# A decoder block on one core: probabilities times values in fp16 parts, and flat tables of turns

## The edit

Probabilities and values are each kept as a high and a low fp16 part, and each head's product is three fp16 matmuls that add in PSUM (high by high, high by low, low by high) instead of one in fp32. ScalarE's copies give the high parts (the probabilities times 1024, which the division by the sum takes out again); VectorE gets five new pieces for each row, pl0 to pl3 and vl, that compute the low parts from PSUM. The attended product now waits for VectorE's piece, and so does the bank of the transposed probabilities. The order of the pieces is no longer made by a step and an offset: each engine, the queue of SyncE as well, has one flat list "name:row" from the first piece of the first row to the last of the last. ScalarE's router logits wait for the exponentials of two rows earlier. In the expert stage the wait for the low part of a tile's input is put on the first matmul instead of ahead of it.

```diff
+PS = 1024.0
...
-ORDER = {n: [(p.split(":")[0], int(p.split(":")[1])) for p in pieces.split()] for n, pieces in {
-    "PE": "px:5 ga1:5 v:2 sc01:2 up0:5 sc23:2 up1:5 pt0:2 cv0:3 Th0:5 pt1:2 at0:2 cv1:3 cv2:3 t5:4 pt2:2 Th1:5 "
-          "at1:2 pt3:2 qk:1 at2:2 at3:2 ro:4 ga0:4 t2:2 cv3:3 t1:0 wo:2 dn:5 t4:3 Tq:1 t3:2 Tk:1 ",
...
-PREPARE = {(2,4): (2,), (2,14): (3,), (2,24): (4,), (3,6): (5,), (3,10): (6,), (3,16): (7,), (3,20): (8,),
...
+TURNS = {
+    "PE":
+        "t1:0 idle7:18 qk:0 idle7:8 idle7:12 Tq:0 Tk:0 t1:1 v:0 sc01:0 sc23:0 pt0:0 pt1:0 pt2:0 idle0:3 at0:0 at1:0 pt3:0 "
+        "qk:1 at2:0 at3:0 t2:0 idle0:5 wo:0 idle0:4 idle0:8 Tq:1 t1:2 t3:0 Tk:1 v:1 sc01:1 sc23:1 cv0:0 pt0:1 pt1:1 at0:1 "
+        "cv1:0 pt2:1 at1:1 pt3:1 cv2:0 qk:2 at2:1 at3:1 cv3:0 t2:1 wo:1 t4:0 Tq:2 Tk:2 t3:1 t1:3 v:2 sc01:2 sc23:2 pt0:2 "
+        "cv0:1 pt1:2 cv1:1 at0:2 at1:2 t5:0 cv2:1 pt2:2 pt3:2 qk:3 at2:2 at3:2 ro:0 ga0:0 t2:2 cv3:1 wo:2 t4:1 t1:4 Tq:3 "
...
+        "Tk:3 t3:2 px:0 ga1:0 v:3 sc01:3 up0:0 up1:0 sc23:3 pt0:3 pt1:3 Th0:0 cv0:2 cv1:2 at0:3 at1:3 t5:1 pt2:3 pt3:3 "
+        "Th1:0 qk:4 cv2:2 at2:3 at3:3 ga0:1 t2:3 ro:1 cv3:2 wo:3 dn:0 t4:2 t3:3 Tq:4 Tk:4 px:1 t1:5 v:4 ga1:1 sc01:4 "
...
+    "DVE":
+        "st1:0 ag1:0 ve1:0 nr1:0 unit:0 bias:0 lo1:0 unit:1 st1:1 ag1:1 ve1:1 nr1:1 rc:0 st1:2 rsum:0 ag1:2 ve1:2 "
+        "copies:0 tql:0 nr1:2 tkl:0 unit:2 unit:3 vl:0 mx0:0 mx1:0 mx2:0 mx3:0 unit:4 lo1:1 pl0:0 pl1:0 unit:5 pl2:0 "
+        "pl3:0 skip:0 rcp:0 on:0 rc:1 lo2:0 rsum:1 r1:0 st2:0 ag2:0 ve2:0 tql:1 tkl:1 nr2:0 unit:6 unit:7 route:0 st1:3 "
...
-        v_sb = ring("v_ones", 2, [P, HEADS, HD + 1])
+        v_hl = [ring(f"v_ones_{n}", 2, [P, HEADS, HD + 1], F16) for n in ("hi", "lo")]
         mx = ring("row_neg_max", 2, [P, QUADS, QUADS])
         sm = ring("probs", 2, [P, QUADS, P])
-        pT = ring("probs_t", 2, [P, QUADS, P])
+        pT = [ring(f"probs_t_{n}", 2, [P, QUADS, P], F16) for n in ("hi", "lo")]
...
-        qk_biased, v_done = signal("qk_copied"), signal("v_copied")
+        qk_biased, v_hi, v_done = signal("qk_copied"), signal("v_hi"), signal("v_copied")
...
-        probs_T, pT_done = signal("probs_transposed", 4), signal("probs_t_copied", 4)
+        probs_T, pT_hi, pT_done = signal("probs_transposed", 4), signal("probs_t_hi", 4), signal("probs_t_copied", 4)
...
                         h = 8 * (g // 2) + 2 * s + g % 2
-                        last = nc.tensor.matmul(bank("av")[:, h * (HD + 1):(h + 1) * (HD + 1)], pT[g % 2][:, s, :],
-                                                v_sb[row % 2][:, h, :], start=True, stop=True, skip_group_check=True)
+                        for a, b, first, end in products(True, True):
+                            last = nc.tensor.matmul(bank("av")[:, h * (HD + 1):(h + 1) * (HD + 1)], pT[a][g % 2][:, s, :],
+                                                    v_hl[b][row % 2][:, h, :], start=first, stop=end, skip_group_check=True)
                     last.then_inc(attended.sem, 1)
...
-            first_rows = {(0, "t1"): (18, 7), (1, "qk"): (8, 7), (1, "t1"): (12, 7), (2, "sc23"): (3, 0), (2, "at3"): (5, 0),
-                          (2, "t1"): (4, 0), (2, "wo"): (8, 0)}
             pe.wait_ge(s_filled, 3)
             keep_busy(8, 7)
             pe.wait_ge(s_ident, 16)
-            for s in range(DRAIN_FROM):
-                for name, behind in ORDER["PE"]:
-                    if 0 <= s - behind < NB:
-                        pieces[name](s - behind)
-                    if (s, name) in first_rows:
-                        keep_busy(*first_rows[(s, name)])
-            for name, row in DRAIN["PE"]:
+            for name, row in turns("PE"):
+                if name in ("idle7", "idle0"):
+                    keep_busy(row, int(name[-1]))
+                    continue
                 pieces[name](row)
...
-                t_xlo.wait(pe, t)
...
                         last = nc.tensor.matmul(psum[2 + t % 2][:, 0:2 * INTER], bxT[a][t % 2][:, kc, :],
                                                 egu[b][:, bass.ds(e, 1), kc, :].rearrange("p a n -> p (a n)"),
                                                 start=first, stop=end)
+                        if kc == 0 and first:
+                            last.wait_op(t_xlo.sem, t + 1, "sem-ge")
...
-                nc.scalar.activation(v_sb[row % 2][:, :, 0:HD], bank("v")[:, 0:E].rearrange("p (h d) -> p h d", d=HD),
-                                     ACT.Copy, scale=1.0 / WS).then_inc(v_done.sem, 1)
+                nc.scalar.activation(v_hl[0][row % 2][:, :, 0:HD], bank("v")[:, 0:E].rearrange("p (h d) -> p h d", d=HD),
+                                     ACT.Copy, scale=1.0 / WS).then_inc(v_hi.sem, 1)
...
-                    nc.scalar.activation(pT[g % 2][:].rearrange("p s n -> p (s n)"), bank(f"pt{g}")[:], ACT.Copy)\
-                        .then_inc(pT_done.sem, 1)
+                    nc.scalar.activation(pT[0][g % 2][:].rearrange("p s n -> p (s n)"), bank(f"pt{g}")[:], ACT.Copy,
+                                         scale=PS).then_inc(pT_hi.sem, 1)
...
                 routed.wait(act, row)
                 picked_done.wait(act, row - 2)
+                ex_done.wait(act, row - 2)
...
+            def probs_lo(g):
+                def piece(row):
+                    pT_hi.wait(dve, row, g + 1)
+                    nc.vector.scalar_tensor_tensor(out=pT[1][g % 2][:].rearrange("p s n -> p (s n)"), in0=bank(f"pt{g}")[:],
+                                                   scalar=PS, in1=pT[0][g % 2][:].rearrange("p s n -> p (s n)"),
+                                                   op0=ALU.mult, op1=ALU.subtract).then_inc(pT_done.sem, 1)
+                return piece
+
+            def v_lo(row):
+                v_hi.wait(dve, row)
+                nc.vector.scalar_tensor_tensor(out=v_hl[1][row % 2][:, :, 0:HD],
+                                               in0=bank("v")[:, 0:E].rearrange("p (h d) -> p h d", d=HD), scalar=1.0 / WS,
+                                               in1=v_hl[0][row % 2][:, :, 0:HD], op0=ALU.mult, op1=ALU.subtract)\
+                    .then_inc(v_done.sem, 1)
 
...
-                nc.vector.memset(v_sb[n][:, :, HD:HD + 1], 1.0).then_inc(s_set, 1)
+                nc.vector.memset(v_hl[0][n][:, :, HD:HD + 1], 1.0).then_inc(s_set, 1)
+                nc.vector.memset(v_hl[1][n][:, :, HD:HD + 1], 0.0).then_inc(s_set, 1)
...
+def turns(engine):
+    return [(t.split(":")[0], int(t.split(":")[1])) for t in TURNS[engine].split()]
```

More of the change, by code:

```diff
@@ L48 @@
 RING = 3
-ORDER = {n: [(p.split(":")[0], int(p.split(":")[1])) for p in pieces.split()] for n, pieces in {
[10 rows of a table removed]
-}.items()}
-DEPTH = 8
-PREPARE = {(2,4): (2,), (2,14): (3,), (2,24): (4,), (3,6): (5,), (3,10): (6,), (3,16): (7,), (3,20): (8,),
[4 rows of a table removed]
-PREPARE_LO = {(2,9): (2,), (2,15): (3,), (2,30): (4,), (2,40): (5,), (3,30): (6,7), (3,42): (8,),
[4 rows of a table removed]
-LOAD = {(1,2): (3,4), (2,2): (5,6,7,8), (3,2): (9,10,11,12), (4,2): (13,14,15,16), (5,2): (17,18), (6,2): (19,20),
-    (7,2): (21,22,23), (8,2): (24,25), (9,2): (26,27), (10,2): (28,29), (11,2): (30,31), (12,2): (32,33,34),
-    (13,2): (35,),}
+TURNS = {
[31 rows of a table added]
+    "ACT":
[31 rows of a table added]
+    "DVE":
[56 rows of a table added]
+    "POOL":
[26 rows of a table added]
+}
 PSUM_ORDER = (
@@ L99, in wait @@
             eng.wait_ge(self.sem, row * self.per + (self.per if k is None else k))
-DRAIN_FROM = NB + 1
-DRAIN = {n: [(p.split(":")[0], int(p.split(":")[1])) for p in pieces.split()] for n, pieces in {
[21 rows of a table removed]
-}.items()}
 LATE_BANKS = (
@@ L471, in _ @@
             load_unit(2)
-            pieces = {"load_x": load_x, "load_ctx": load_ctx, "store_shared": store_shared}
+            pieces = {"x": load_x, "c": load_ctx, "acc": store_shared, "zero": clear, "unit": load_unit}
             sp.wait_ge(s_filled, 3)
[L474 to L483, removed]
+            for name, n in turns("SP"):
+                pieces[name](n)
             conv_ready.wait(sp, NB - 1)
@@ L1037, in _, with bias_hi, route_hi @@
                 pieces |= {f"th{c}": shared_tanh(c), f"hh{c}": inner_split(c)}
-            for s in range(DRAIN_FROM):
-                if s == 2:
-                    split_unit(0)
-                    act.wait_ge(s_bias, 32)
-                    nc.scalar.activation(brow[:], stage[:, RING - 1, :], ACT.Copy, scale=WS).then_inc(s_const_hi, 1)
-                    split_unit(1)
-                if s == 3:
-                    act.wait_ge(s_late, NLATE)
-                    nc.scalar.activation(wr[0][:], wr_f[:], ACT.Copy, scale=WS).then_inc(s_const_hi, 1)
-                for n, (name, behind) in enumerate(ORDER["ACT"]):
-                    for u in PREPARE.get((s, n), ()):
-                        split_unit(u)
-                    if 0 <= s - behind < NB:
-                        pieces[name](s - behind)
```

(77 more changed lines are left out.)

## What the kernel has to compute

```python
x = x + attention(layernorm(x))        # 16 heads; bias, rope, causal softmax, then Wo
x = x + xattn(layernorm(x), k, fside, ctx, ctx, 8)   # causal convolution over 128 positions, gated by ctx
x = x + moe(layernorm(x))              # top 4 of 16 experts, and a shared expert

# in attention
scores = jnp.einsum('bshd,bthd->bhst', q, k) / jnp.sqrt(jnp.asarray(D, x.dtype))
scores = jnp.where(causal[None, None], -jnp.inf, scores)
attn = jax.nn.softmax(scores, axis=-1)
out = jnp.einsum('bhst,bthd->bshd', attn, v).reshape(B, S, E)   # the product that changes
return out @ Wo + bo
```

## Baseline

| | |
|---|---|
| time, median of 3 runs | 609.69 us (607.63 to 611.21) |
| span of the profiled execution | 607.9 us |
| PE busy | 575.1 us, 95% of the span |
| VectorE (DVE) busy | 479.1 us, 79% |
| ScalarE (ACT) busy | 413.0 us, 68% |
| GpSimd (POOL) busy | 387.7 us, 64% |
| the probabilities-times-values matmuls (L597) | 512 instructions, 60.7 us busy, 256 ns each |
| chain that ended last, by engine | PE 78%, issue 7%, POOL 6%, DVE 4%, ACT 3% |

### Its profile

How to read it: one execution, slowest core, us unless ns; L and a number is a source line. 1 busy time by engine, 2 the same in 40 slices (tenths; PEclk the granted TensorE clock), 3 DMA queues, 4 the chain that set the end, 5 groups by cost and what they waited for, 6 DMA issues and landing times.

```text
span 607.9 us, 18533 instructions
## 1 busy us (share of the span) xinstructions
PE 575.1 (95%) x5887; PEld 466.1 (77%) x5887; DVE 479.1 (79%) x1454; ACT 413.0 (68%) x1060; POOL 387.7 (64%) x419
## 2 busy tenths in 40 slices
PE   8889899999999999999999999998899999999991
PEld 3558679888898898888888889876677777777770
DVE  4657788878878688798877776687688899999993
ACT  4876876878768778787686775832266666666661
POOL 1146768879888888878787877776300355555563
PEclk9998999999999999999999999989999999999996
DMA  7826333243243332423222020011444578877853
GB/s 227 295 80 174 92 111 122 80 132 116 92 135 79 114 115 62 148 83 129 90 87 86 14 87 24 32 45 63 146 128 135 175 222 237 235 238 233 243 179 112
DMA packets 55681, 78.99 MB, mean 130 GB/s; under 512 B 7202, under 2 KB 46370, under 8 KB 55588
## 3 DMA queue, kind: packets, MB, share of 16 engines
q1 hardware_dynamic: 37300, 48.56, 26.4%
q0 software_dynamic: 6912, 18.88, 10.2%
q10 hardware_dynamic: 11376, 10.36, 4.9%
HBM read 44.48 MB, written 33.29 MB: 128 GB/s over the span
## 4 chain that ended last, share of the span: by engine, by line
PE 78%; issue 7%; POOL 6%; DVE 4%; ACT 3%; DMA 1%; POOLq 0%; DVEq 0%; ACTq 0%
PE ps L832 12%; PE ps L705 9%; PE ps L597 7%; PE ps L632 6%; PE ps L528 5%; PE ps L727 5%; PE ps L855 4%; PE ps L652 3%; PE ps L585 3%; PE ps L636 3%; PE ps L844 3%; PE ps L821 3%; POOL kv_lo L1577 2%; PE ps L568 2%; PE ps L558 2%
## 5 line engine op out<-in xcount | busy, mean ns | idle before, releaser
L1577 POOL TENSOR_TENSOR kv_lo<-kv,kv_hi 128x512 f16<-128x512 f32 x64 | 80.9, 1265 | 30.2 <-ACT kv_hi L972 29.5
L1643 POOL DMA_INDIRECT toeplitz_lo<-y_slots,slots x44 | 42.5, 965 | 81.0 <-DMA y_slots<-kv 61.6
L832 PE MATMUL ps<-w_gate_up_hi,toeplitz_hi 128*128 x316 | 84.0, 314 | 1.4 <-DVE toeplitz_hi L1482 1.1
L1565 POOL TENSOR_TENSOR kv<-ctx_t_sb,v_t 128x512 f32<-128x512 f32 x60 | 64.9, 1090 | 16.0 <-ACT v_t L962 15.9
L1609 POOL DMA_INDIRECT x_slots<-x_norm,slots x60 | 65.0, 1084 | 15.1 <-issue 14.3
L942 ACT ACTIVATE probs<-ps,row_neg_max 128x128 f32<-128x128 f32 x256 | 71.5, 391 | 0.3 <-DVE row_neg_max L1150 0.3
L597 PEld LDWEIGHTS ps<-v_ones,probs_t 128*128 128x128 f32 x512 | 62.2, 192 | 2.2
L597 PE MATMUL ps<-v_ones,probs_t 128*128 128x17 f32 x512 | 60.7, 256 | 0.0
L1537 POOL TENSOR_TENSOR ln_rstd<-ln_var,minus_half 128x1 f32<-128x1 f32 x48 | 30.3, 632 | 43.1 <-DVE ln_var L1105 43.1
L632 PE MATMUL ps<-kv_hi,toeplitz_hi 128*128 128x128 f16 x256 | 56.7, 221 | 1.3 <-POOL kv_lo L1577 0.7
L632 PE MATMUL ps<-kv_hi,toeplitz_lo 128*128 128x128 f16 x256 | 56.6, 221 | 0.0
(11 more groups left out here) (238 smaller groups left out, 2058.0 us busy)
## 6 DMA issues: line engine op xcount, KB each, us to landing
stage<-in_w_units SPq DMA_DIRECT2D x36, 512.0 KB, 3.7
x_slots<-zeros SPq DMA_DIRECT2D x15, 512.0 KB
toeplitz_hi<-x_slots SPq DMA_DIRECT2D x40, 128.0 KB, 2.8
y_slots<-stage ACTq DMA_DIRECT2D x40, 128.0 KB
y_slots<-kv ACTq DMA_DIRECT2D x39, 128.0 KB
kv_hi<-x_slots SPq DMA_DIRECT2D x20, 128.0 KB
x_slots<-zeros SPq DMA_DIRECT2D x1, 2432.0 KB
kv_lo<-x_slots SPq DMA_DIRECT2D x19, 128.0 KB
```

What stands on the lines that cost most here:

```text
L832: last = nc.tensor.matmul(psum[2 + t % 2][:, 0:2 * INTER], bxT[a][t % 2][:, kc, :], egu[b][:, bass.ds(e, 1), kc, :].rearrange("p a n -> p ...
L1565: nc.gpsimd.tensor_tensor(kv[g % 2][:], cs.broadcast_to([P, SIDE, SIDE, SIDE]), vs.broadcast_to([P, SIDE, SIDE, SIDE]), ALU.mult).then_inc ...
L1577: nc.gpsimd.tensor_tensor(flat(kvh[1][g % 2]), kv[g % 2][:].rearrange("p h j i -> p (h j i)"), flat(kvh[0][g % 2]), ALU.subtract).then_inc ...
L1643: pool.indirect_dma_start(out=yg[n][j], out_offset=None, in_=ybuf[0:(last_tile(row, j) + 1) * P], in_offset=bass.IndirectOffsetOnAxis(ap=s ...
```

## A guess before measuring

First-stage rows, bound by PE at 24 us, would become bound by VectorE (about 22.4 us of work, pieces waiting in order) at about 23 us: 1 us gained on 16 rows, 16 us, giving 594 us, between 575 and 611.

## On the chip

Run time went up by 4.9%.

The changed kernel takes 639.53 us (median of 4 runs, 637.80 to 641.36) against 610.12 us (607.63 to 611.21): 1.0487 times as long, 95% interval 1.0458 to 1.0517. It is 29 us slower; 594 us were forecast.

The account below looks back on a forecast made before the run.

Parts of the forecast that it names:

- PE's saving: First stage, 16 rows: cheaper fp16 product matmuls save PE 2.1 us a row, 34 us in all; demand 24 to 21.9 us.
- VectorE's cost: First stage: four 128x512 PSUM reads and one half as wide add 3.1 us a row to VectorE's 19.4 us.
- VectorE as the next limit, at rows of about 23 us: First stage: VectorE, needing about 22.4 us a row, replaces PE as the limit; rows fall from 24 to about 23 us.
- the 16 us: First stage: the whole forecast gain, 1 us on each of 16 rows.
- The new lists put at nothing: New lists at both ends of the order of pieces, put at nothing, as was the expert stage's moved wait.
- The rival that the prediction named: First stage: VectorE's other waits stay, rows lengthen by 1.4 us, some 22 us in all, 632 us; slower: chance 0.15.

## Review

### Why the prediction was wrong

The main cause of the slowdown is the new order of the pieces, which puts GpSimd's list, and in it the block of four scatters of a row, on the chain that sets a row. The flat lists alone, with the fp32 product put back, took 657.12 us, 46 us more than the kernel before. With the scatters replaced by plain DMAs to fixed places (the routing left out), which takes 45 us of work, gaps and waits off GpSimd, the changed kernel took 593.75 us, 46 us less than as it stands; the same edit in the kernel before, where PE is busy 59.87 of 60 us, changed nothing (610.62 against 610.92 us). Of those 46 us of the flat lists 26 came back with the old order for the four computing engines and only SyncE's new list kept (630.88 us); the rest came with weights that SyncE's list then brought late, for four of which ScalarE waited 24 us. What ties GpSimd's place on the chain to the order and not to the product is VectorE's wait for GpSimd's root in a layer norm: 3.3 us in the kernel before, 3.2 with the product alone changed, 21.0 with the order alone changed, 16.4 with both. Plain DMAs were not tried in the two kernels with one change alone.

The product is no gain by itself either: put by hand into the old order it took 638.65 us, 28 us more than before, and there PE waited 25.6 us for the low parts of the probabilities. With the scatters as they are, no order was run in which the new product beats the kernel before.

- **PE's saving.** The prediction gave PE 2.1 us less in each row, 34 us in all. Right in the main: 24 of the new matmuls took 0.59 us where the fp32 ones took 1.70, and PE's busy time fell by 20 us, though its mean granted clock was lower (0.965 against 0.987); with the scatters to fixed places, at 0.985, it fell by 29 us.
- **VectorE's cost.** Forecast 3.1 us a row. Right: 42.2 + 6.7 us over 16 rows is 3.1 us.
- **VectorE as the next limit, at rows of about 23 us.** This did not come: in the kernel as changed no engine was full (PE 52.76 of 60 us, VectorE 54.31, part of that stretched by GpSimd), and computing 8 instead of 512 columns of each low part of the probabilities saved 6 us (633.19 us, one run). With the scatters to fixed places VectorE was busy 57.67 of 60 us, but PE 58.38, so which of them limits is not shown. That this run took 593.75 us, the 594 forecast, is luck: it has 45 us less of GpSimd's work, which was no part of the forecast, and its rows, 23.8 us apart against 24.1, bring only some 5 of the 16 us.
- **The new lists put at nothing.** This is the step that failed. The prediction put the new lists at both ends at nothing and gave the new order of the rows between them no term at all; it added up the work of PE and VectorE. Measured alone, the lists cost 46 us. Each engine goes through its list in order, so a piece that waits holds all behind it on its engine, and through them the others. In the changed kernel GpSimd stands 2.03 us before the first scatter of one row for VectorE's slot numbers, spends 5 us on four, and only then takes the root of another row's layer norm, whose variance had been ready for 4.4 us; VectorE waits 3.48 us for it in its own list, ScalarE then 5.38 us for VectorE, and PE 2.66 us for ScalarE's norm. How much of PE's idle time comes of such chains was not added up.
- **The rival that the prediction named**, that VectorE's other waits stay as they are and 632 us result, came close in time but not in kind: in the old lists the new product does cost that much (638.65 us), with PE waiting for the low parts, but in the new ones taking most of the low parts' work away gave back only 6 us.

Not settled: whether moving the scatters within GpSimd's list would give the time back, as they were made cheaper and never moved; which part of them weighs most (their 1.0 us, the 0.3 us gap, or the wait for the slots), since one edit took all three; what in the four lists would have to move; and how much of the time goes to VectorE's instructions that GpSimd holds up. With the scatters to fixed places VectorE's busy time fell from 546.4 to 528.5 us with its own work unchanged. And with GpSimd's products for the convolution replaced by memsets, 20 us of GpSimd's busy time and 20 us of the whole went (619.72 us) while VectorE's wait for the root stayed at 17.6 us: that wait is a sign of GpSimd's place on the chain, not a measure of what it costs.

### What to carry to other kernels

When a change rewrites the order of engines that run in order, price the order and the arithmetic each by itself: run the new order with the old arithmetic, and the new arithmetic in the old order. Here the order alone cost 46 us and the arithmetic alone 28, and both together 29: the two do not add. An engine that is 60% busy can hold up the others if its list puts a block of long work for one row ahead of a 0.6 us step that another row needs; the view of waits shows it as a small step that other engines wait for (here GpSimd's root in the layer norm: 16.4 us against 3.3). Test it by making the block cheaper in the kernel after and in the kernel before: here 45 us less of GpSimd's work gave 46 us back in the one and nothing in the other.

### What the runs showed of the hardware

In the changed kernel a VectorE instruction with both operands in SBUF stood through several GpSimd instructions in a row. From its timeline, two VectorE instructions of one shape, and GpSimd beside the second:

```profile
273.55 1.21 DVE L1443 SCALAR_TENSOR_TENSOR w_down_lo<-stage,w_down_hi 128x1024 f16<-128x1024 f32 x1
...
275.86 6.34 DVE L1443 SCALAR_TENSOR_TENSOR w_down_lo<-stage,w_down_hi 128x1024 f16<-128x1024 f32 x1
```

```profile
275.74 0.58 POOL L1633 TENSOR_TENSOR ln_rstd<-ln_var,minus_half 128x1 f32<-128x1 f32 x1
276.29 2.26 POOL L1673 TENSOR_TENSOR kv_lo<-kv,kv_hi 128x512 f16<-128x512 f32 x2
278.52 0.54 POOL L1633 TENSOR_TENSOR ln_rstd<-ln_var,minus_half 128x1 f32<-128x1 f32 x1
279.04 2.08 POOL L1661 TENSOR_TENSOR kv<-ctx_t_sb,v_t 128x512 f32<-128x512 f32 x2
```

GpSimd's instructions follow each other without a gap until 281.12 us. VectorE's second instruction ends at 282.20 us, 1.08 us behind them; the first, of the same shape, took 1.21 us in all while GpSimd issued scatters. The Trainium skill, in "SBUF — State Buffer", section "SBUF: two separate sides", calls the port pair that the two engines share "an exclusive lock, not a bandwidth split", held for the whole instruction, and says that a VectorE instruction with two SBUF inputs meets it only against GpSimd operations that read SBUF. The trace agrees as far as one run goes, in which memsets took the place of GpSimd's products for the convolution and of their low parts: VectorE's 128x16 instructions for the slot keys, two SBUF inputs each, averaged 173 ns there, against 377 to 531 in the other runs. The times above fit a waiting instruction that was not let in between these six of GpSimd's.

An idle PE cost twice. Around that hold-up, by windows:

```profile
262.00:277.00 15.00, 13.43 (x131) 10.30 (x129) 14.59 (x48) 11.38 (x28) 11.04 (x13) 1.00 0.29 85
277.00:284.00 7.00, 2.62 (x42) 2.40 (x41) 7.00 (x6) 3.14 (x9) 4.56 (x6) 0.82 0.22 84
284.00:291.00 7.00, 7.00 (x100) 5.84 (x98) 4.99 (x9) 4.68 (x8) 2.68 (x4) 0.69 0.01 2
```

PE waited 4.38 us for the low parts of the probabilities, and from 284 to 291 us, with PE busy throughout, the granted clock was 0.69, which is part of the time at the lower of its two levels (1.2 of 2.4 GHz). Three 128-column matmuls of the convolution took 0.32 us there and 0.17 us six microseconds later.
